# First attention: score products issued in pairs, with the maxima and the value products between the pairs

## The diff under test

Each key tile's four scores are issued as two pairs, one product for each half of the array. A pair has a single wait, which stands for both banks. The product for the maxima that stood ahead of scores now stands behind a pair, and the value products of the tile before follow the second pair and its maxima. The bank of each score and ScalarE's and VectorE's programs stay as they are.

```diff
--- before.py
+++ after.py
@@ -930,58 +930,42 @@
                                 pe.wait_ge(s_in[u2], 16 * LOADS * i2 + 16 * LOADS)
                             maxima(n + LAG, u2, m)
 
+                    def pair(ready, n, u, kt, i):
+
+                        exp_done(*ready)
+                        score(n, u, kt, i)
+                        score(n, u, kt, i + 1)
+
+                    pair((n, 0, 3), n, u, 1, 0)
                     ahead_maximum(0)
-                    exp_done(n, 0, 2)
-                    score(n, u, 1, 0)
-                    exp_done(n, 0, 3)
-                    score(n, u, 1, 1)
+                    pair((n, 1, 0), n, u, 1, 2)
                     ahead_maximum(1)
-                    score(n, u, 1, 2)
-                    exp_done(n, 1, 0)
-                    score(n, u, 1, 3)
                     values(n, u, 0)
                     if follow:
                         exp_done(n, 1, 1)
                         turn(n + 1, u1)
 
+                    pair((n, 1, 3), n, u, 2, 0)
                     ahead_maximum(2)
-                    exp_done(n, 1, 2)
-                    score(n, u, 2, 0)
-                    exp_done(n, 1, 3)
-                    score(n, u, 2, 1)
-                    ahead_maximum(3)
                     if follow:
                         pe.wait_ge(s_turned, n + 2)
-                    score(n, u, 2, 2)
-                    exp_done(n, 2, 0)
-                    score(n, u, 2, 3)
+                    pair((n, 2, 0), n, u, 2, 2)
+                    ahead_maximum(3)
                     values(n, u, 1)
 
+                    pair((n, 2, 2), n, u, 3, 0)
                     ahead_maximum(4)
-                    exp_done(n, 2, 1)
-                    score(n, u, 3, 0)
-                    exp_done(n, 2, 2)
-                    score(n, u, 3, 1)
+                    pair((n, 3, 0), n, u, 3, 2)
                     ahead_maximum(5)
-                    exp_done(n, 2, 3)
-                    score(n, u, 3, 2)
-                    exp_done(n, 3, 0)
-                    score(n, u, 3, 3)
                     values(n, u, 2)
 
+                    if follow:
+                        pe.wait_ge(s_shift[u1], 32 * (i + (u + 1) // SLOTN) + 32)
+                        pair((n, 3, 2), n + 1, u1, 0, 0)
                     ahead_maximum(6)
                     if follow:
-                        pe.wait_ge(s_shift[u1], 32 * (i + (u + 1) // SLOTN) + 32)
-                        exp_done(n, 3, 1)
-                        score(n + 1, u1, 0, 0)
-                        exp_done(n, 3, 2)
-                        score(n + 1, u1, 0, 1)
+                        pair((n + 1, 0, 0), n + 1, u1, 0, 2)
                     ahead_maximum(7)
-                    if follow:
-                        exp_done(n, 3, 3)
-                        score(n + 1, u1, 0, 2)
-                        exp_done(n + 1, 0, 0)
-                        score(n + 1, u1, 0, 3)
                     values(n, u, 3)
 
                 pe.wait_ge(s_clear, CLEARED)
```

## The computation

```python
scores = jnp.einsum('bqhd,bkhd->bhqk', Q, K) / math.sqrt(D)
probs = jax.nn.softmax(scores, axis=-1)
out = jnp.einsum('bhqk,bkhd->bqhd', probs, V).reshape(b, s, H * D)
```

## Where the time went without the edit

| What | us |
|---|---|
| Time before, median of 3 runs (lowest, highest) | 3228.93 (3226.75, 3234.03) |
| Profiled execution, its own time | 3237.58 |
| Span of the profiled execution | 3235.8 |
| Score products of this attention, first to last start | 265.1 to 957.4 |
| TensorE idle ahead of a score product, ended by an exponential | 78.9 |
| ScalarE exponentials here, busy; idle ahead of them | 528.6; 108.5 |
| VectorE maxima here, busy; idle ahead of them | 603.1; 126.2 |
| TensorE maxima, scores, value products, busy | 202.2, 294.4, 274.5 |

### Its profile

One profiled execution on the slowest core, in us unless ns is written; L12 is line 12 of the kernel. 1 busy time (PEld: TensorE's weight loads), 2 busy tenths in 40 slices (PEclk: granted clock), 3 DMA queues, 4 the chain that ended last, 5 costly groups with the idle time before them and its releaser, 6 DMA issues. The chain is left out here.

```text
span 3235.8 us, 50323 instructions
## 1 busy us (share of the span) xinstructions
PE 2528.5 (78%) x15808; PEld 1515.7 (47%) x15808; DVE 1738.5 (54%) x1954; ACT 1269.9 (39%) x2237; POOL 780.8 (24%) x1017
## 2 busy tenths in 40 slices
PE   6847888888877899977636554576799799999971
PEld 4321222222214677722215443443576688888861
DVE  3638888888855333378837600145333454544534
ACT  1215888888870344322310043403444233333320
POOL 1330101010101222211210000000470555555546
PEclk9977999999997899988868777888899899999995
DMA  3331111111112000011158577540020221112114
GB/s 131 117 114 50 60 58 59 58 58 60 57 58 94 1 0 0 1 42 43 35 76 95 68 111 110 102 172 31 32 101 1 86 67 64 62 65 84 44 44 142
DMA packets 157402, 214.59 MB, mean 66 GB/s; under 512 B 26040, under 2 KB 111960, under 8 KB 154200
## 3 DMA queue, kind: packets, MB, share of 16 engines
q1 hardware_dynamic: 151152, 196.33, 24.2%
q0 software_dynamic: 6144, 16.79, 1.6%
HBM read 122.73 MB, written 89.52 MB: 66 GB/s over the span
## 5 line engine op out<-in xcount | busy, mean ns | idle before, releaser
L1054 DVE TENSOR_REDUCE att_top<-att_ps_m 128x2 f32<-128x1024 f32 x512 | 603.1, 1221 | 126.2 <-PE att_ps_m L891 126.2
L1028 ACT ACTIVATE att_prob<-att_ps_s 128x512 f32<-128x512 f32 x1024 | 528.6, 603 | 108.5 <-PE att_ps_s L907 108.4
L907 PE MATMUL att_ps_s<-att_qx,att_kx 51*128 51x512 bf16 x1024 | 294.4, 383 | 78.9 <-ACT att_prob L1028 78.9
L2052 POOL TENSOR_TENSOR exp_hid_low<-exp_hid,exp_hid_high 128x256 fp32r<-128x256 f32 x320 | 244.5, 786 | 289.2 <-DVE exp_hid_high L2082 289.2
L918 PE MATMUL att_ps_o<-att_prob,att_v 128*32 128x512 f32 x2048 | 274.5, 608 | 0.1
L891 PE MATMUL att_ps_m<-att_kx,att_qx 48*128 48x512 bf16 x1024 | 202.2, 392 | 34.6 <-DMA att_v<-v_rows 27.6
L2082 DVE CAST exp_hid_high<-exp_hid 128x256 fp32r<-128x256 f32 x320 | 121.6, 380 | 185.9 <-ACT exp_hid L2026 184.5
L125 PE MATMUL exp_ps_h<-exp_x_low,exp_w_high 128*128 128x256 f32 x640 | 199.2, 311 | 2.6 <-POOL exp_w_low L2046 2.6
L907 PEld LDWEIGHTS att_ps_s<-att_qx,att_kx 51*128 51x128 bf16 x1024 | 78.9, 95 | 244.8 <-ACT att_prob L1028 210.7
L2026 ACT ACTIVATE exp_hid<-exp_ps_h,exp_b 128x256 f32<-128x256 f32 x320 | 151.8, 474 | 106.2 <-PE exp_ps_h L127 106.2
L125 PE MATMUL exp_ps_y<-exp_w_low,exp_hid_high 128*128 128x256 f32 x640 | 189.7, 296 | 0.0
(11 more groups left out here) (265 smaller groups left out, 5506.8 us busy)
## 6 DMA issues: line engine op xcount, KB each, us to landing
o_rows<-att_o SPq DMA_DIRECT2D x96, 256.0 KB, 2.1
q_parts<-prj_parts SPq DMA_DIRECT2D x144, 128.0 KB
exp_w<-in_exp_w SPq DMA_DIRECT2D x16, 1024.0 KB
att_qx<-q_parts SPq DMA_DIRECT2D x128, 96.0 KB
max_qx<-q_parts SPq DMA_DIRECT2D x48, 256.0 KB
att_qx<-q_parts SPq DMA_DIRECT2D x48, 256.0 KB
expert_rows<-row_zero SPq DMA_DIRECT2D x42, 256.0 KB, 3.0
exp_rows<-expert_rows SPq DMA_DIRECT2D x42, 256.0 KB
```

The source lines that it names most:

```text
L907: pe.matmul(ps_s[bank(kt, i)][:, :], kx[u][lo:lo + ROWS_S, kt * P:(kt + 1) * P], qx[u][lo:lo + ROWS_S, jj, :], start=True, stop=True).then ...
L1028: act.activation(prob[:, kt % 2, HEADS[h], :], ps_s[bank(kt, h)][:, :], ACT.Exp, scale=SCALE).then_inc(s_prob, 1)
L1054: dve.tensor_reduce(top[w][:, :, m:m + 1], ps_m[m % RING][:, :, :], AX.X, ALU.max).then_inc(s_top, 1)
L2052: pool.tensor_tensor(hid2[v][1][:, f, :], hid[f % KEEP][:, :], hid2[v][0][:, f, :].bitcast(FP32), ALU.subtract).then_inc(s_hid_low, 1)
```

## Expected

No engine is full in the first attention; a loop between PE and ScalarE sets the pace. Waits of 0.12 and 0.06 us give 0.18 x 64 groups = 11.5 us on 3228.9: predicted 3240 us, range 3226 to 3253.

## Timing with the edit

Slower: a run takes 0.58% more time than it did.

The kernel took 3245.67 us (median of 7 runs, 3241.78 to 3255.83) against 3228.93 us before (7 runs, 3223.64 to 3234.03). The ratio, taken over all runs and not from the two medians, is 1.0058, with a 95% interval of 1.0041 to 1.0075: slower by 13 to 24 us.

A forecast was written before the change was run, and what follows sets the result against it.

The forecast's parts named there:

- The loop between TensorE and ScalarE keeps its length in tiles 2 and 3: First attention: the maximum only moves from behind the values to ahead of them, 2.68 us again, no change in these tiles.
- Maxima on both halves pass to the values at the same price: Maximum to values takes 0.32 us; without the extra 0.10, tiles 2 and 3 would save 0.2 us per group together.
- What is added is the single wait: Tile 1's first pair waits for the last exponential of the tile before: 2.80 against 2.68 us, adding 0.12.
- 0.06 us ahead of tile 2: Tile 2's first pair waits likewise, but the turn of the maxima blocks PE until about 2.85 us already; 0.06 estimated.
- The sum: Added waits ahead of tiles 1 and 2 in the first attention: 0.18 us x 64 groups = 11.5 us on 3228.9.

## Looking back

### Why the time was forecast and its main cause was not

The main cause of the slowdown is that ScalarE's copy of the previous group's output now holds up the first exponential of key tile 1. The copy always stood ahead of it in ScalarE's queue, but before the change TensorE made the group's first maximum product while the copy ran. Now this product comes behind the first pair, and the eighth maximum has moved ahead of the last value products. With the kernel before and only these two maxima moved, a group took 11.04 us instead of 10.84. With the copy cut to an eighth of its columns a group fell from 11.05 to 10.89 us in the new order, and stayed at 10.84 us in the old one. So of the 0.21 us that were added to a group, the copy explains 0.16; times 64 groups that is 10 us.

- **The loop between TensorE and ScalarE keeps its length in tiles 2 and 3** (first score, its exponential, the score that waits for it, a maximum, the value products; the maximum only moved within the loop). Right: 2.69 us each after, 2.69 and 2.68 before. That TensorE's shorter busy time did not help is seen in its idle time ahead of the scores, which rose from 78.9 to 146.3 us.
- **Maxima on both halves pass to the values at the same price.** Right: the value products start 0.32 us after a maximum's start (613.56 to 613.88), as they did after a single score (612.64 to 612.96 before). Had they started 0.10 us sooner, the kernel could have become faster; that did not happen.
- **"What is added is the single wait" of a pair for the last exponential of the tile before, 0.12 us ahead of tile 1.** This is the step that failed. The wait lengthened the tile ahead of it (tile 0) by 0.02 us, and with every score waiting for its own bank again a group still took 11.04 us. The term was too large because exponentials that follow each other start 0.49 us apart, not 0.52, and the third starts 0.42, not 0.49, after its score. (The 0.52 is a quarter of the 2.06 us that four take; each lasts 0.60 and they overlap, so the distance is 0.49.) The last one lets TensorE go at 2.71 us into the tile, which the value products nearly reach by themselves at 2.69.
- **0.06 us ahead of tile 2, by the same wait next to the turn of the maxima (the small product that transposes them).** The forecast's own figures do not give this term: they have the wait end at 2.80 us into tile 1, and the turn out of the way only at 2.85. Tile 1 grew by 0.18 instead (2.78 to 2.96), and by another cause. The prediction left ScalarE's output copy out of the sum. Before, the way from the last value products to the next score held a maximum product (0.22 us), and the copy ran at the same time. After, no product stands there, and another maximum has come ahead of the value products, so its 0.22 us are still in the way while nothing of TensorE runs underneath the copy: the copy starts 0.11 us after the score instead of 0.09 before it, and the exponential behind it starts 0.59 instead of 0.42 us after its score.
- **The sum.** 0.18 us for a group was forecast and 0.21 measured; 3240 us was forecast and 3245.67 us measured. The nearness is partly luck: one term was too large by 0.10 us, another too small by 0.12.

About 0.05 us of a group remain with the short copy in the new order. By tile they are 0.04 in tile 0 (2.73 against 2.69) and 0.01 in tile 1. That the 0.04 come from the wait of tile 1's pair for the last exponential of tile 0 fits (the pair starts 0.65 us after that exponential's start, as other waiting scores do), but it was not isolated.

### What to carry to other kernels

Before a product is moved in an engine's queue, write down for each place what runs on the other engines at that time. Here a product that ran underneath another engine's work cost nothing, and a product a few places earlier lay in the loop. Sum the loop with every instruction that stands in the queue of the second engine, the rare ones too (one copy in 18 ScalarE instructions of a group here), for one of them set most of the price of this change. Filling the array better did not help here, since TensorE waited for ScalarE's answer.

The Trainium skill, Perfetto Trace Analysis, section Optimizing Scalar/DVE Operations, says that where ScalarE is not saturated but opens gaps on other engines, splitting its instructions may let work end sooner. The trace has this condition: ScalarE was busy 9.39 of 11.05 us in a group, and its copy held up the loop. With a copy of 0.21 instead of 0.59 us the group fell to 10.89 us, but that copy did less work. A copy in pieces, with exponentials between them, was not tried, so no run here shows what the splitting brings.

### What the runs showed of the hardware that was not expected

The time from a score's start to its exponential's start was not one number. For the first exponential of a tile without the copy it was 0.49 us (611.50 to 611.99 in the kernel before). It was still 0.50 us where ScalarE had ended the cast behind the turn only 0.14 us before the exponential (615.05 to 615.55 after the change, the cast from 615.15 for 0.26 us). But behind a copy cut to an eighth, which was too short to hold the exponential, it was 0.41 us in the old order (603.77 to 604.18) and 0.43 us in the new one (609.84 to 610.27), and the third exponential of a tile came 0.42 us after its score (621.58 to 622.00 after the change). This is why the short copy brought 0.16 us and not the 0.09 that were expected from the time without a copy. What makes the difference stays open.
